# A state-space stage on one core: moved reads, sums and weight loads between the steps of a pair

## The chip, the cores and the metric

The kernel runs on one core of a Trainium2 chip. A core has five engines that each work through a list of their own: TensorE (PE, matrix products), VectorE (DVE), ScalarE (ACT), GpSimd (POOL) and SyncE (SP, which here starts every transfer). They wait for each other by semaphores. The metric is the time of one execution on the device in microseconds (us).

## The reference

Eight sequences of 256 tokens with 128 features pass through four Mamba layers, a feed-forward layer with weights and activations rounded to 4 bits in blocks of 16, an attention layer with 16 heads, and the feed-forward layer again, each with a layer norm ahead and a residual behind. The change touches the Mamba layers. One of them computes:

```python
xz = jnp.einsum('bld,ed->ble', x, in_w);  xi, z = jnp.split(xz, 2, axis=-1)
xc = silu(causal_conv4(xi, cw) + cb)                      # called u in the kernel
dt, Bm, Cm = jnp.split(jnp.einsum('bld,ed->ble', xc, xp_w), [8, 24], axis=-1)
delta = softplus(jnp.einsum('blr,dr->bld', dt, dtw) + dtb)
A = -jnp.exp(A_log)
# for each time t, over 256 channels d and 16 states s:
h = jnp.exp(delta_t[:, :, None] * A) * h + (delta_t * u_t)[:, :, None] * B_t[:, None, :]
y_t = jnp.einsum('bds,bs->bd', h, C_t) + u_t * D
out = jnp.einsum('bld,od->blo', y * silu(z), ow)
```

## The kernel before, in words

**Pairs and steps.** Two sequences form a pair. Four layers by four pairs of sequences give 16 pairs, n = 0 to 15, in the order of the layers (`lay(n) = n // 4`). A pair is worked in 16 steps k; each step does four of the 16 states for half of the channels and one sequence. With K = 16 n + k, a step is a chain over four engines:

- `inject(K)` (L518 to L543, products L539): TensorE multiplies a matrix that has B on diagonals (`b_diag`) with the transposed delta times u (`du_t`) into one of two halves of `acc`. It waits for the scan of K-2.
- `decays(K)` (L754 to L767): four exponentials of ScalarE, after the scan of K-4. Four buffers.
- `scans(K)` (L892 to L900): four running sums in time on VectorE. They need injection and decays.
- `products(K)` (L983 to L993): GpSimd multiplies the states with C. It writes one of three double buffers and waits until an earlier one is added up.
- `add_states(H)` (L557 to L570): TensorE adds the products of two steps (H = K // 2) onto y. One sum is two parts of 16 products of 64 x 256.

**What lies between.** Along with the steps of pair n the pair n+1 is made ready, and the in-projection and convolution of pair n+2. TensorE makes the combined projection (`xp`), transposes B (`bt`), makes the delta projection (`dt`), the skip product (`skip`), the output projection of the pair before (`out`), the gate projections (`z`), and transposes delta times u (`dut`). ScalarE copies their results out (`read_xp`, `read_bt`, `read_z`, `read_out`, `read_dut`) and makes softplus in three parts. VectorE does the gating (`gating`, L902) once all sums of a pair are there, behind the scans of step 4 of the next pair.

**What sets the order.** It is written out by hand: for each engine a loop over n and k with conditions on k says what stands behind or ahead of the step's own work. An engine runs its list strictly in that order.

**The ring.** All the results in between go through two banks of PSUM in turn. `Ring.plan` (L176 to L197) lists the uses in the order in which TensorE makes them; a use waits until the use two places before has been read. `dt` so waits for both copies of `read_bt`, and the `xp` that follows in pair 0 waits for what stood two places ahead of it.

**SyncE.** `c_store` and `b_store` write C and B to DRAM, `c_spread` loads C on all partitions, and `diagonals(G)` (L359 to L366) loads the matrix for the injections 4G to 4G+3 into one of two buffers. `weights(la)` (L316 to L324) starts the seven loads of a layer's weights.

**The start.** The weights of the feed-forward layer are rounded during the start, in steps that pass between GpSimd, VectorE and ScalarE (`ffn_weights`).

Of the kernel before, what the change touches and what calls it, by code (L numbers as in the profile page):

```python
# [156 lines left out]
class Ring:  # L157
# [18 lines left out]
    def plan(self, n):  # L176


        def use(kind, m):
            if 0 <= m < NPAIR:  # L180
                self.nth[kind, m] = len(self.order)
                self.order.append((kind, m))

        if n < 0:
            use("xi0", 0), use("xi1", 0), use("conv0", 0), use("conv1", 0)
            use("xp", 0), use("bt0", 0), use("bt1", 0), use("dt0", 0), use("dt1", 0), use("dut0", 0), use("dut1", 0)
            return
        use("xp", n + 1), use("bt0", n + 1), use("bt1", n + 1), use("dt0", n + 1), use("dt1", n + 1)
        if n == 0:
            use("z0", 0), use("z1", 0)  # L190
        use("out", n - 1)
        if n == NPAIR - 1:
            use("gate", n), use("up", n), use("down", n)
        use("z0", n + 1), use("z1", n + 1)
        use("dut0", n + 1), use("dut1", n + 1)
        use("xi0", n + 2), use("xi1", n + 2), use("conv0", n + 2), use("conv1", n + 2)
# [23 lines left out]
def mamba_stage(core, x, w_xi, w_z, w_xp, w_dt, w_out, chan, ident_in, c_rows, diag_rows, w_ffn):  # L220
# [3 lines left out]
    with ExitStack() as stage:  # L224
# [88 lines left out]
        with nc.Block(no_gpsimd_drain=True) as block:  # L313
            @block.sync
            def _(sp):
# [72 lines left out]
                for n in range(NPAIR):  # L388
                    diagonals(4 * n + 2)
                    if n + 1 < NPAIR:  # L390
                        c_store(n + 1)
                        c_landed(n + 1)
                        c_spread(n + 1, 0)
                    for g in range(1, SG):
                        diagonals(4 * n + 2 + g)
                        if g == 1:
                            b_store(n + 1)
                        if n + 1 < NPAIR:
                            c_spread(n + 1, g)
                    if n % PAIRS == 0 and lay(n) + 1 < DEPTH:  # L400
                        if n:
                            ring.wait_filled(sp, "out", n - 1)
                        weights(lay(n) + 1)

            @block.tensor
            def _(t):
# [181 lines left out]
                for n in range(NPAIR):  # L588
                    more, H = n + 1 < NPAIR, n * HSUMS
                    for k in range(SUBS):  # L590
                        inject(n * SUBS + k + 2)
                        if n == 0 and k == 0:
                            conv(1, range(CONV))
                        if k == 0 and n:
                            add_states(H - 2)
                        if k == 1 and n:
                            add_states(H - 1, [0])
                        if k == 2 and more:
                            xp(n + 1)
                        if k == 3 and more:  # L600
                            bt(n + 1)
                        if k == 3 and n:
                            add_states(H - 1, [1])
                        if k == 4:
                            if more:
                                dt(n + 1)
                            skip(n)
                            add_states(H, [0])
                        if k == 5:
                            add_states(H, [1])  # L610
                            add_states(H + 1, [0])
                        if k == 6:
                            add_states(H + 1, [1])
                            add_states(H + 2, [0])
                        if k == 7:
                            add_states(H + 2, [1])
                        if k == 8 and n:
                            out(n - 1)
                        if k == 8 and n == 0:
                            z(0, 0)  # L620
                            z(0, 1)
                        if k == 9 and more:
# [26 lines left out]
            def _(a):  # L649
# [132 lines left out]
                read_xp(0)  # L782
                read_bt(0)
                first_softplus(0)
                ffn_weights.quant.scalar_step(a, 0)
                first_softplus(1)
# [5 lines left out]
                for n in range(NPAIR):  # L792
                    more = n + 1 < NPAIR
                    for k in range(SUBS):
                        if k == 3 and more:
                            read_xp(n + 1)
                        if k == 4 and more:
                            read_bt(n + 1)
                        if k == 10 and n == 0:
                            read_z(0)  # L800
                        if k == 10 and n and not last_layer(n - 1):
# [7 lines left out]
                        if k == 1:  # L809
# [4 lines left out]
                            if n:  # L814
                                silu_gate(n)
                            nc.scalar.preload_act_table_set(EXP_LOG)
                        if k == 5 and more:
                            magnitude(n + 1, 0)
                            magnitude(n + 1, 1)
# [12 lines left out]
            def _(v):  # L832
# [97 lines left out]
                first_diagonals()  # L930
                softplus(0, 0)
                first_times_u(0)
                second_pad()
                softplus(0, 1)
                first_times_u(1)
                ffn_weights.quant.vector_round(v, 0)
                for n in range(NPAIR):
# [14 lines left out]
            def _(p):  # L952
# [43 lines left out]
                layer_weights(0)  # L996
                ffn_weights.pool_normal(p)
                ffn_weights.pool_dequant(p)
                second_diagonals()
                for n in range(NPAIR):  # L1000
# [1024 lines left out]
```

How the kernel before makes its waits and increments, by code:

```python
    def wait(self, eng, step, turn=0):  # L67
        eng.wait_ge(self.sem, self.value(step, turn))
# [2 lines left out]
def need(eng, sem, value):  # L71
    if not isinstance(value, int) or value > 0:
        eng.wait_ge(sem, value)
# [133 lines left out]
    def wait_filled(self, eng, kind, n):  # L208
        eng.wait_ge(self.s_full, self.nth[kind, n] + 1)
# [1 line left out]
    def wait_read(self, eng, kind, n):  # L211
        if kind[:2] == "dt":
            eng.wait_ge(self.s_delta, 2 * n + int(kind[2:]) + 1)
        elif kind[:4] == "conv":
            eng.wait_ge(self.s_u, 2 * n + int(kind[4:]) + 1)
        else:
            eng.wait_ge(*self.reader[kind, n])
# [116 lines left out]
                def c_landed(n):  # L334
                    sp.wait_ge(s_scr, 64 * (n + 1))
# [1 line left out]
                def c_spread(n, g):  # L337
                    if n:
                        sp.wait_ge(s_prod, (n - 1) * SUBS + 4 * g + 4)
                    rows = c_rows[n % 2, g * SG:(g + 1) * SG].rearrange("s e t -> s (e t)")
                    sp.dma_start(c_rep[:, g, :, :], rows.unsqueeze(0).broadcast_to([P, SG, PT])).then_inc(s_crep[g], 16)
# [1 line left out]
                def b_store(n):  # L343
                    if n >= NPAIR:
                        return
                    ring.wait_read(sp, "bt1", n)
                    if n < 2:
                        sp.wait_ge(s_rows0[n], 16)
                    else:
                        for half in s_bd:
                            sp.wait_ge(half, 16 * (2 * n - 3))
# [54 lines left out]
                def first_turn(p):  # L407
                    t.wait_ge(s_norm, p + 1)
                    for i in range(4):
```

## Time and profile before

| | us |
|---|---|
| median of 3 runs | 1072.09 |
| lowest, highest | 1070.75, 1073.25 |
| the profiled execution | 1072.09 |
| its span | 1070.4 |
| TensorE busy | 955.4 |
| VectorE busy | 911.6 |
| GpSimd busy | 760.8 |
| ScalarE busy | 753.7 |

The Mamba stage takes the span up to about 728 us; the rest is feed-forward, attention and feed-forward. Busy time is a sum over the span; engines overlap. The idle time in brackets in a time line is the time just before an operation, with the operation that ended it.

### The profile page before, as it was taken

To read this page: it belongs to the slowest core of one execution; us is meant where nothing else is said; L and a number is where in the kernel's file an instruction comes from. 1 tells how busy PE (TensorE), PEld (TensorE's weight loads), DVE (VectorE), ACT (ScalarE), POOL (GpSimd) and SP (SyncE) were. 2 spreads that over 40 slices of the span, in tenths; PEclk is the share of its full clock that TensorE was granted. 3 is DMA by queue.
4 is the path that set the end of the run, shared out by engine and by line. 5 is a ranking of instruction groups with operands and counts; after the bars stand their busy time and mean duration, and the time that the engine had idled before them with its cause. 6 is when DMAs were issued, how large, how long until landed. Compare 5 with 4: busy or idle time off the path is not lost. (4 is left out here: it accounts for less than half of the span.)

```text
span 1070.4 us, 29741 instructions
## 1 busy us (share of the span) xinstructions
PE 955.4 (89%) x11909; PEld 581.4 (54%) x11909; DVE 911.6 (85%) x1750; ACT 753.7 (70%) x1653; POOL 760.8 (71%) x426
## 2 busy tenths in 40 slices
PE   6799999999999999999999999884577999995675
PEld 2455555555555555555555556552354666663354
DVE  6789999998999999989999999988994666665994
ACT  5879898898898988988989879842331555544341
POOL 1698998999999989999899899992451232221352
PEclk9799999999999999999999999997988999997697
DMA  5745445454544454534544445305700201000001
GB/s 191 269 140 169 147 135 171 139 162 144 163 154 151 134 174 144 178 121 166 159 145 137 171 142 164 121 21 129 153 12 1 40 3 22 2 2 1 0 2 39
DMA packets 69208, 120.88 MB, mean 113 GB/s; under 512 B 40008, under 2 KB 51088, under 8 KB 60048
## 3 DMA queue, kind: packets, MB, share of 16 engines
q1 hardware_dynamic: 69072, 118.98, 35.5%
q8 instruction: 95, 1.56, 0.6%
q14 instruction: 41, 0.34, 0.1%
HBM read 111.10 MB, written 6.29 MB: 110 GB/s over the span
## 5 line engine op out<-in xcount | busy, mean ns | idle before, releaser
L898 DVE TENSOR_TENSOR_SCAN hid<-decay,acc 128x256 f32<-128x256 f32 x1024 | 604.6, 663 | 40.7 <-PE acc L539 40.4
L993 POOL TENSOR_TENSOR prod<-hid,c_rep 128x1024 f32<-128x1024 f32 x256 | 600.5, 2377 | 43.7 <-DVE hid L898 32.6
L765 ACT ACTIVATE decay<-delta,a_neg 128x255 f32<-128x255 f32 x1024 | 428.2, 501 | 47.6 <-DVE hid L898 47.4
L539 PE MATMUL acc<-b_diag,du_t 64*64 64x256 f32 x4096 | 273.0, 382 | 15.5 <-DVE hid L898 12.2
L567 PE MATMUL ring<-prod,ident 64*64 64x256 f32 x4096 | 255.5, 379 | 2.2 <-POOL prod L993 2.2
L539 PEld LDWEIGHTS acc<-b_diag,du_t 64*64 64x64 f32 x4096 | 147.9, 134 | 124.3 <-DVE hid L898 55.0
L567 PEld LDWEIGHTS ring<-prod,ident 64*64 64x64 f32 x4096 | 151.9, 133 | 83.4 <-issue 22.7
L1823 POOL TENSOR_SCALAR_AFFINE_SELECT att_probs<-att_probs 128x512 f32<-128x512 f32 x64 | 40.8, 637 | 110.7 <-ACT att_probs L1868 110.7
L1868 ACT ACTIVATE att_probs<-acc 128x384 f32<-128x384 f32 x128 | 55.8, 488 | 55.5 <-PE acc L1618 55.5
L444 PE MATMUL ring<-xpad,diag_cw 64*64 64x512 f32 x512 | 60.4, 588 | 0.1
L1616 PE MATMUL acc<-att_qk 17*128 17x256 f32 x256 | 53.6, 426 | 0.5 <-ACT att_probs L1868 0.4
L1315 PE MATMUL acc<-wdT,ffn_hqT 128*128 128x128 f32 (+1 forms) x192 | 31.6, 326 | 24.8 <-ACT ffn_hqT L1355 18.3
L1066 ACT ACTIVATE ffn_h_step<-ffn_h_step,ffn_minus_step 128x704 f32<-128x704 f32 x16 | 14.1, 882 | 55.2 <-DVE ffn_h_step L1060 55.2
L1052 POOL TENSOR_TENSOR ffn_h_value<-ffn_h,ffn_h_inv 128x704 f32<-128x704 f32 x16 | 23.6, 1474 | 41.1 <-DVE ffn_h_value L1075 30.8
L1608 PE MATMUL ring<-att_qk 17*128 17x256 f32 x256 | 47.1, 426 | 0.6 <-DVE att_qk L1764 0.6
L1297 PE MATMUL ring<-wgT,ffn_xqT 128*128 128x352 f32 x64 | 30.9, 571 | 14.9 <-ACT ffn_silu L1349 11.5
L1315 PEld LDWEIGHTS acc<-wdT,ffn_hqT 128*128 128x128 f32 (+1 forms) x192 | 28.1, 230 | 29.0 <-ACT ffn_hqT L1355 22.0
L1757 DVE TENSOR_REDUCE att_npk<-ring 128x2 f32<-128x512 f32 x64 | 43.6, 682 | 0.0
L1756 DVE TENSOR_REDUCE att_npk<-ring 128x2 f32<-128x256 f32 x64 | 27.0, 422 | 19.3 <-PE ring L1607 19.3
L1764 DVE TENSOR_TENSOR att_qk<-att_qk,acc 128x256 f32<-128x256 f32 x32 | 13.4, 419 | 28.6 <-PE acc L1644 28.6
L980 POOL TENSOR_TENSOR du<-delta,u 128x512 f32<-128x512 f32 x30 | 37.6, 1277 | 0.0
L1618 PE MATMUL acc<-att_qk 17*128 17x128 f32 x256 | 33.5, 269 | 0.0
(178 smaller groups left out, 1277.9 us busy)
## 6 DMA issues: line engine op xcount, KB each, us to landing
c_rep<-c_rows SPq DMA_DIRECT2D x64, 1024.0 KB, 4.8
b_diag<-diag_rows SPq DMA_DIRECT2D x62, 512.0 KB, 3.8
diag_rows<-zeros SPq DMA_DIRECT2D x2, 2048.0 KB, 12.3
att_qk<-in_pos_q SPq DMA_DIRECT2D x4, 768.0 KB
att_qk<-in_pos_k SPq DMA_DIRECT2D x4, 768.0 KB
att_qk<-att_dense SPq DMA_DIRECT2D x24, 64.0 KB
resid<-in_x SPq DMA_DIRECT2D x4, 256.0 KB, 3.1
c_rows<-bc SPq DMA_DIRECT2D x64, 8.0 KB, 1.5
```

What stands on the lines that cost most here:

```text
L444: last = nc.tensor.matmul(out[h * HALF:(h + 1) * HALF, :], diag_cw[rows, lay(n) % 2, h, k, :], xpad[rows, h, :, k:k + SEQ], start=(k == 0) ...
L539: last = nc.tensor.matmul(inj[m * HALF:(m + 1) * HALF, K % 2, at:at + HALF * SG], du_t[rows, n % 2, e, chans:chans + HALF], b_diag[rows, K ...
L567: last = nc.tensor.matmul(y[h * HALF:(h + 1) * HALF, at], ident[rows, rows], prod[rows, H % PRODS, h, s, :], start=False, stop=(H % HSUMS ...
L765: last = nc.scalar.activation(decay[:, K % DECAYS, s, 1:], delta[:, n % 2, h, e * SEQ + 1:(e + 1) * SEQ], ACT.Exp, scale=a_neg[:, lay(n) % ...
L898: last = nc.vector.tensor_tensor_scan(hid[:, K % HIDS, s, :], decay[:, K % DECAYS, s, :], rows[:, s, :], 0.0, ALU.mult, ALU.add)
L993: nc.gpsimd.tensor_tensor(prod[:, K // 2 % PRODS, h], hid[:, K % HIDS, :, :], c_rep[:, g, :, at], ALU.mult).then_inc(s_prod, 1)
L1315: last = nc.tensor.matmul(down_bank[:, i * P:(i + 1) * P], hqT[0:FK[j], k % 2, j, i * P:(i + 1) * P], core.wdT[0:FK[j], j, :], start=(j == ...
L1608: return nc.tensor.matmul(out[:, P:SPAN], q[:, P:], k, start=False, stop=True, skip_group_check=True)
L1616: nc.tensor.matmul(out[:, 0:SEQ], k[:, 0:P], q, start=True, stop=True)
L1757: last = nc.vector.tensor_reduce(npk[:, g % 2, 1, at], score_bank(u)[:, :, P:SPAN], AX, ALU.max, negate=True)
L1823: nc.gpsimd.affine_select(at, at, [[0, 4], [1, P]], ALU.is_ge, zero, base=0, channel_multiplier=-1).then_inc(s_causal, 1)
L1868: banks.read(nc.scalar.activation(probs[:, g % 3, js[i], 0:SPAN], banks.bank(f"t{i}", u)[:, 0:SPAN], ACT.Exp, scale=SCALE), f"t{i}", u)
```

## The change

Six moves, and no operation is added or left out:

- **SyncE:** `weights(lay(n) + 1)` of the first pair of a layer stands behind the first `c_spread` of the next pair, ahead of the other three groups; with it goes the wait for the output projection of the pair before.
- **TensorE:** the second half of the last sum of the pair before goes from step 3 to step 2; the sums H, H+1, H+2 are done whole in steps 5, 6, 7; the gate projections of pair 0 go from step 8 to step 1, with their place in the ring.
- **ScalarE:** `read_bt` goes behind the decays of step 4; the copies of the gate projections of pair 0 go from step 10 to step 3, ahead of `read_xp`; in the start `scalar_step` goes ahead of the first softplus.
- **VectorE:** in the start the rounding goes ahead of both softplus parts and the second padding behind them.
- **GpSimd:** in the start the second diagonals go ahead of the last operation on the feed-forward weights.

```diff
@@ Ring.plan
         if n < 0:
             ...
             use("xp", 0), use("bt0", 0), use("bt1", 0), use("dt0", 0), use("dt1", 0), use("dut0", 0), use("dut1", 0)
+            use("z0", 0), use("z1", 0)
             return
         use("xp", n + 1), use("bt0", n + 1), use("bt1", n + 1), use("dt0", n + 1), use("dt1", n + 1)
-        if n == 0:
-            use("z0", 0), use("z1", 0)
         use("out", n - 1)
@@ sync
                         c_spread(n + 1, 0)
+                        if n % PAIRS == 0 and lay(n) + 1 < DEPTH:
+                            if n:
+                                ring.wait_filled(sp, "out", n - 1)
+                            weights(lay(n) + 1)
                     for g in range(1, SG):
                         diagonals(4 * n + 2 + g)
                         if g == 1:
                             b_store(n + 1)
                         if n + 1 < NPAIR:
                             c_spread(n + 1, g)
-                    if n % PAIRS == 0 and lay(n) + 1 < DEPTH:
-                        if n:
-                            ring.wait_filled(sp, "out", n - 1)
-                        weights(lay(n) + 1)
@@ tensor
+                        if n == 0 and k == 1:
+                            z(0, 0)
+                            z(0, 1)
...
                         if k == 2 and more:
                             xp(n + 1)
+                        if k == 2 and n:
+                            add_states(H - 1, [1])
                         if k == 3 and more:
                             bt(n + 1)
-                        if k == 3 and n:
-                            add_states(H - 1, [1])
                         if k == 4:
                             if more:
                                 dt(n + 1)
                             skip(n)
-                            add_states(H, [0])
-                        if k == 5:
-                            add_states(H, [1])
-                            add_states(H + 1, [0])
-                        if k == 6:
-                            add_states(H + 1, [1])
-                            add_states(H + 2, [0])
-                        if k == 7:
-                            add_states(H + 2, [1])
+                        if k in (5, 6, 7):
+                            add_states(H + k - 5)
                         if k == 8 and n:
                             out(n - 1)
-                        if k == 8 and n == 0:
-                            z(0, 0)
-                            z(0, 1)
@@ scalar
                 read_bt(0)
+                ffn_weights.quant.scalar_step(a, 0)
                 first_softplus(0)
-                ffn_weights.quant.scalar_step(a, 0)
                 first_softplus(1)
...
                         if k == 3 and more:
+                            if n == 0:
+                                read_z(0)
                             read_xp(n + 1)
-                        if k == 4 and more:
-                            read_bt(n + 1)
-                        if k == 10 and n == 0:
-                            read_z(0)
...
                         decays(n * SUBS + k + 3)
...
+                        if k == 4 and more:
+                            read_bt(n + 1)
@@ vector
                 first_diagonals()
-                softplus(0, 0)
-                first_times_u(0)
+                ffn_weights.quant.vector_round(v, 0)
+                for e in range(2):
+                    softplus(0, e)
+                    first_times_u(e)
                 second_pad()
-                softplus(0, 1)
-                first_times_u(1)
-                ffn_weights.quant.vector_round(v, 0)
@@ gpsimd
                 ffn_weights.pool_normal(p)
+                second_diagonals()
                 ffn_weights.pool_dequant(p)
-                second_diagonals()
```

The lines of the changed kernel have numbers that are lower by 1 to 10. First ScalarE in steps 2 to 6 of a pair, before (L765 decays, L705 `read_xp`, L714 `read_bt`, L720 the first part of softplus; x4 is one group of decays):

```order
L816 ACT_TABLE_LOAD
L765 ACTIVATE decay<-delta,a_neg 128x255 x4
L705 ACTIVATE bc<-ring,ident_pair 128x2x2x64
L765 ACTIVATE decay<-delta,a_neg 128x255 x4
L714 ACTIVATE b_t<-ring 128x2x4x4 x2
L765 ACTIVATE decay<-delta,a_neg 128x255 x8
L720 ACTIVATE soft<-ring 128x512 x2
```

And after the change, at the same place:

```order
L806 ACT_TABLE_LOAD
L757 ACTIVATE decay<-delta,a_neg 128x255 x4
L697 ACTIVATE bc<-ring,ident_pair 128x2x2x64
L757 ACTIVATE decay<-delta,a_neg 128x255 x8
L706 ACTIVATE b_t<-ring 128x2x4x4 x2
L757 ACTIVATE decay<-delta,a_neg 128x255 x4
L712 ACTIVATE soft<-ring 128x512 x2
```

The copies into `b_t` have two groups of decays between them and the copy into `bc`, where there was one.

TensorE in steps 2 to 5 of a pair, before (L539 injection, L463 `xp`, L473 `bt`, L484 `dt`, L553 `skip`, L567 sums, where x8 is half of one):

```order
L539 MATMUL acc<-b_diag,du_t 64x256 x8
L463 MATMUL ring<-u,wx 64x256 x4
L539 MATMUL acc<-b_diag,du_t 64x256 x8
L473 MATMUL ring<-ident,bc 128x16 x4
L567 MATMUL ring<-prod,ident 64x256 x8
L539 MATMUL acc<-b_diag,du_t 64x256 x8
L484 MATMUL ring<-bc,wd 128x256 x4
L553 MATMUL ring<-u,diag_d 64x512 x4
L567 MATMUL ring<-prod,ident 64x256 x8
L539 MATMUL acc<-b_diag,du_t 64x256 x8
L567 MATMUL ring<-prod,ident 64x256 x16
```

And after the change:

```order
L538 MATMUL acc<-b_diag,du_t 64x256 x8
L462 MATMUL ring<-u,wx 64x256 x4
L566 MATMUL ring<-prod,ident 64x256 x8
L538 MATMUL acc<-b_diag,du_t 64x256 x8
L472 MATMUL ring<-ident,bc 128x16 x4
L538 MATMUL acc<-b_diag,du_t 64x256 x8
L483 MATMUL ring<-bc,wd 128x256 x4
L552 MATMUL ring<-u,diag_d 64x512 x4
L538 MATMUL acc<-b_diag,du_t 64x256 x8
L566 MATMUL ring<-prod,ident 64x256 x16
```

One half of a sum went ahead of an injection, another behind one; the rest keeps its order.

SyncE in pair 4, before, from the store of C to the first two of the seven weight loads:

```order
L332 DMA c_rows<-bc 16x2x64 x4
L341 DMA c_rep<-c_rows 128x2048
L366 DMA b_diag<-diag_rows 128x1024
L357 DMA diag_rows<-b_t 64x16x4 x2
L341 DMA c_rep<-c_rows 128x2048
L366 DMA b_diag<-diag_rows 128x1024
L341 DMA c_rep<-c_rows 128x2048
L366 DMA b_diag<-diag_rows 128x1024
L341 DMA c_rep<-c_rows 128x2048
L318 DMA wxi<-in_w_xi 128x256
L319 DMA ch<-in_chan 128x44
```

And after the change, from the same store:

```order
L331 DMA c_rows<-bc 16x2x64 x4
L340 DMA c_rep<-c_rows 128x2048
L317 DMA wxi<-in_w_xi 128x256
L318 DMA ch<-in_chan 128x44
L319 DMA wx<-in_w_xp 128x128
L321 DMA wd<-in_w_dt 9x256 x2
L322 DMA wz<-in_w_z 128x256
L323 DMA wo<-in_w_out 128x256
L365 DMA b_diag<-diag_rows 128x1024
L356 DMA diag_rows<-b_t 64x16x4 x2
L340 DMA c_rep<-c_rows 128x2048
```

The weight loads, and the wait that stands ahead of the first of them, are now ahead of three loads of `b_diag`, of the store of B and of three loads of C.

## Rows read from the trace of the kernel before

**Rows 1.** The page's head and its first part: busy us, share, instructions.

```profile
span 1070.4 us, 29741 instructions
...
PE 955.4 (89%) x11909; PEld 581.4 (54%) x11909; DVE 911.6 (85%) x1750; ACT 753.7 (70%) x1653; POOL 760.8 (71%) x426
```

**Rows 2.** Busy time by stretch, pair 4 from gating to gating.

```profile
core 0: us, PE busy (x) PEld busy (x) DVE busy (x) ACT busy (x) POOL busy (x), PEclk, DMA share, GB/s
...
221.95:264.83 42.88, 42.38 (x600) 24.41 (x596) 40.06 (x68) 37.88 (x85) 40.00 (x18) 1.00 0.51 162
```

**Rows 3.** Time line of TensorE, step 9: start, length, operation, count, [idle before].

```profile
107.27 1.09 PE L539 MATMUL acc<-b_diag,du_t 64*64 64x256 f32 x16 [0.50 <-DVE hid L898]
...
664.76 1.09 PE L539 MATMUL acc<-b_diag,du_t 64*64 64x256 f32 x16 [0.43 <-DVE hid L898]
```

**Rows 4.** Time line of VectorE, gating in pair 4.

```profile
221.95 1.22 DVE L907 TENSOR_TENSOR yg<-ring,gate 128x1024 f32<-128x1024 f32 x1 [0.36 <-PE ring L567]
```

**Rows 5.** Time line of ScalarE, pair 4, steps 3 to 5.

```profile
220.22 1.69 ACT L765 ACTIVATE decay<-delta,a_neg 128x255 f32<-128x255 f32 x4
221.81 0.26 ACT L714 ACTIVATE b_t<-ring 128x32 f32<-128x32 f32 x2
221.97 3.30 ACT L765 ACTIVATE decay<-delta,a_neg 128x255 f32<-128x255 f32 x8
```

**Rows 6.** Time line of TensorE, pair 4, steps 3, 4 and 8 to 10.

```profile
220.48 0.37 PE L473 MATMUL ring<-ident,bc 16*128 16x16 f32 x4
220.79 1.09 PE L567 MATMUL ring<-prod,ident 64*64 64x256 f32 x16
221.70 1.04 PE L539 MATMUL acc<-b_diag,du_t 64*64 64x256 f32 x16
222.67 1.13 PE L484 MATMUL ring<-bc,wd 9*128 9x256 f32 x8
...
233.51 1.98 PE L510 MATMUL ring<-yg,wo 128*128 128x512 f32 x4
235.99 1.09 PE L539 MATMUL acc<-b_diag,du_t 64*64 64x256 f32 x16 [0.50 <-DVE hid L898]
...
238.93 1.09 PE L539 MATMUL acc<-b_diag,du_t 64*64 64x256 f32 x16
```

**Rows 7.** Time line of TensorE, pair 1, step 3.

```profile
91.74 0.39 PE L473 MATMUL ring<-ident,bc 16*128 16x16 f32 x4 [0.85 <-ACT bc L705]
```

**Rows 8.** Time line of GpSimd, pair 4, products(5) to (8).

```profile
225.58 9.37 POOL L993 TENSOR_TENSOR prod<-hid,c_rep 128x1024 f32<-128x1024 f32 x4 [1.12 <-DVE hid L898]
```

**Rows 9.** Time line of SyncE's queue, pair 4.

```profile
226.75 0.34 SPq L366 DMA_DIRECT2D b_diag<-diag_rows  x1
...
254.66 0.43 SPq L318 DMA_DIRECT2D wxi<-in_w_xi  x1
...
257.23 0.45 SPq L324 DMA_DIRECT2D wo<-in_w_out  x1
```

**Rows 10.** The tile `b_diag`, all its loads.

```profile
DMA to landing us min/median/max: 3.7/3.8/7.3
```

**Rows 11.** Busy time by stretch in pair 0; columns as in rows 2.

```profile
44.00:46.00 2.00, 0.73 (x12) 0.33 (x4) 1.87 (x4) 2.00 (x6) 2.00 (x2) 1.00 0.79 324
...
48.00:50.00 2.00, 2.00 (x12) 1.11 (x14) 2.00 (x4) 2.00 (x7) 2.00 (x1) 0.50 0.06 11
...
54.00:56.00 2.00, 2.00 (x40) 1.28 (x36) 1.22 (x3) 2.00 (x5) 0.25 (x1) 0.93 0.15 18
```

**Rows 12.** Time line of TensorE, pair 0, steps 3 to 5.

```profile
43.33 1.09 PE L539 MATMUL acc<-b_diag,du_t 64*64 64x256 f32 x16
...
47.56 2.08 PE L484 MATMUL ring<-bc,wd 9*128 9x256 f32 x8 [0.45 <-ACT b_t L714]
...
53.04 1.66 PE L539 MATMUL acc<-b_diag,du_t 64*64 64x256 f32 x16
```

**Rows 13.** Time line of VectorE, the first scans.

```profile
31.73 7.20 DVE L898 TENSOR_TENSOR_SCAN hid<-decay,acc 128x256 f32<-128x256 f32 x12
```

## The prediction

> **What bounds the kernel now.** I read the page's first part, then the stretches, then the time lines of TensorE, ScalarE and SyncE over one pair, because the change moves work inside a pair. The page gives TensorE 89% of the span [rows 1]. The reader should not stop there: this is an average. In the stretch of one pair (221.95 to 264.83, 42.88 us) TensorE is busy 42.38 us, VectorE 40.06 and GpSimd 40.00 [rows 2]. So from the second pair to the fifteenth TensorE is the bound and the period of 42.88 us is its own work plus one idle gap of 0.50 us. That gap comes back at the same place in each of the 14 pairs from n=1 to n=14, 12 times with 0.50 us and twice with 0.43 (first 107.27, last 664.76) [rows 3]. It stands before the injection of step 9, where TensorE waits for the scan of step 9. VectorE's largest wait with a named place in the part that is moved is 0.36 us before the gating [rows 4]. Whatever makes TensorE wait longer in a pair is paid in full, 13 times; what only shifts its order inside a run of continuous work is paid nothing. In the last pair, and from about step 4 of pair 14, VectorE is the bound, because two long operations of TensorE (in-projection and convolution of pair n+2) are no longer issued.
>
> I name a step by k (0 to 15) and by pair n. In step k TensorE injects K = k+2, then does the extra work of that step.
>
> **Term 1: the read of B is put behind a group of decays (ScalarE).** Before, in pair 4: decays(6) run 220.22 to 221.8, the two copies into b_t start at 221.81, decays(7) and (8) follow at 221.97 [rows 5]. TensorE transposes B at 220.48, injects at 221.70 and starts the delta projection at 222.67 without an idle bracket [rows 6]. That projection writes the two banks from which b_t is copied, so it waits for both copies. After, decays(7) stand ahead of them. Two groups take 3.30 us [rows 5], so one takes 1.60 to 1.65 from start to start. The copies start at 221.81 + 1.60 = 223.4 and end at 223.7 (0.26 us for both). With about 0.05 us for the signal the delta projection starts at 223.75 instead of 222.67: 1.08 us late. Behind it on TensorE stand the skip product, injection(7) and everything else, so all of it moves by 1.08 us.
>
> Is ScalarE perhaps free earlier? Its chain in front is tied to the same convolution as TensorE's, since the activation of u waits for that, and decays(7) need only scan(3), finished at about 219.2. So no slack appears when the pair as a whole is later.
>
> What is saved against this is the 0.50 us gap at step 9: TensorE now comes later than the scan there. Its arrival was 235.99 - 0.50 = 235.49; it becomes 236.57. The scan of step 9 ends no later than before (about 235.9), as the gating, below, starts earlier and injections (7) to (10) still come ahead of the scans that take them, by 0.5 us or more. Net per pair: 1.08 - 0.50 = 0.58 us. For n=2 to 13, 12 pairs: 7.0 us. In n=1 ScalarE has one more activation; TensorE waits there 0.85 us for the copy of the projection [rows 7]. By the same steps the delta projection moves by about 1.27, net 0.8. In n=14 VectorE is the bound from step 4 on, and it gains the 0.36 us of its wait. Term 1: 7.0 + 0.8 - 0.4 = **+7.4 us**. The lower bound of the loss per pair is 0 (the copies are not late), the upper is a whole decay group, 1.65 us, or 1.2 net of the gap less what signal delays take: 0 to 17 us in all; I take the sum, because each of its pieces has a row.
>
> **Term 2: state sums in whole pieces (TensorE).** Half a sum goes from step 3 to 2, and three sums go from halves in steps 4 to 7 to wholes in 5 to 7. The count of multiplications is the same, and what stands ahead of injection(6) is the same too, so its 221.70 stays. The sum of the last states ends one injection and one transpose earlier, so the gating's 0.36 us wait goes [rows 4]. On a bound TensorE that brings nothing, except in n=14. The price is that sum 0 of a pair ends at about 228.6 and not 227.4, and GpSimd's product(6), which would start at 225.58 + 2.34 = 227.9 [rows 8], starts 0.7 us later. GpSimd waits 1.12 us in this pair just before [rows 8], and has 2.9 us idle over the pair [rows 2]; the transposes of du at step 11 have over 4 us to spare. **0 us**, bounds -0.4 and +0.7 a pair.
>
> **Term 3: the weights of the next layer are issued at the head of pairs 0, 4 and 8 (SyncE).** Before, they were the last thing of the pair: the first at 254.66, the last of seven at 257.23, ended 257.68, 3.05 us with the gaps [rows 9]. Now they stand ahead of the load of the third group's diagonal matrix, which is taken by injection(12) at step 10. In pairs 4 and 8 SyncE also waits, ahead of the first of the seven, until TensorE has written the output projection of the pair before, which is at step 8. Before, the diagonal load was issued at 226.75 [rows 9], twelve us ahead of its use at 238.93 [rows 6]. After: the projection starts at 233.51, takes 1.98 [rows 6], ends at 235.49, and by term 1 at 236.57. Plus 0.06 for the signal, plus 3.05 for seven issues: the load is issued at 239.68. It lands 3.7 us at least, 3.8 in the median, 7.3 at most after issue [rows 10]: 243.5. Injection(12) would start at 238.93 + 0.58 = 239.51. TensorE, VectorE and ScalarE then all stand for 243.5 - 239.5 = 4.0 us, and since TensorE has no idle time to give back later, all of it stays. Queued behind the waiting SyncE are also the store of B's diagonals, the loads for the next pair and the next diagonal load; followed in the same way the latter lands at about 250.5, five us ahead of its injection. With a little for the weights still in flight I take 4.2 us a pair, twice: **+8.4 us**; bounds 3.9 and 7.5 each. In pair 0 there is no such wait and the seven issues fit in the time in which SyncE waits for injection(7) anyhow: 0.
>
> The Trainium skill (DMA: Bandwidth & Descriptors, section Queues, rings and completion order) says that an engine consumes the descriptors of one ring in their order. By that rule the diagonal load stands behind what is left of some 0.5 MB of weights on SyncE's ring and would land nearer to the maximum than to the median. The row of the landing times has both ends; no diagonal load of this trace that stood behind seven weight loads was urgent.
>
> **Term 4: the granted clock.** In 44 to 46 us TensorE worked 0.73 of 2.00 us, and in 48 to 50 it was granted half speed (1.2 GHz) although it then worked without a gap [rows 11]. It was back at full speed (2.4 GHz) by 54 to 56, so it stayed down for about 7 us. An injection took 1.66 us there against 1.04 to 1.09 at 2.4 GHz, the delta projection 2.08 against 1.13 [rows 6, 12]. In term 3 TensorE stands still for 4 us at a stretch, longer than it did there before the clock fell. Half speed over 3.5 to 7 us, part of it in the gap itself, costs 0 to 3.4 us; I take 2 each: **+4 us**. The gap of 1.1 us of term 1 is hardly longer than that of 0.85 us at 91.7 [rows 7], which left the clock alone (0 from this).
>
> **Term 5: the start and pair 0.** VectorE rounds the feed-forward weights before the softplus, ScalarE's step for it goes into a wait of 1.4 us, GpSimd makes the second diagonals first. The first scan now starts at 31.73 right behind the rounding [rows 13]; after, the chain through du_t and the injection ends at about 31.1: -0.6. The gate projections of pair 0 go from step 8 (1.98 us of TensorE at 2.4 GHz) to step 1, into a stretch where TensorE waits. But the projection of pair 1 now needs their banks copied, and ScalarE does that behind decays(5): injection(5) at 46.5 and not 43.3. If the clock falls as before, injection(7) starts at 54.4 and not 53.04 [rows 12], TensorE then has 1.1 us less to do up to step 9: about +0.6. If it does not fall, -1.3. **0 us**, bounds -1.6 and +1.5.
>
> **Sum.** 7.4 + 0 + 8.4 + 4 + 0 = 19.8 us on an execution of 1072.1 us (span 1070.4 [rows 1] and 1.7 around it), which is also the median of the three runs: 1091.9. I forecast **1091 us**.
>
> **Rivals.**
> A. Only term 1 holds: the late diagonal load is covered (it would have to need over 4 us less, or the output projection would have to be written earlier). 1072 + 7.4 = 1080. Against it: twelve us of lead become minus four, by rows. 12%.
> B. Only terms 3 and 4 hold: the b_t copies find ScalarE free or the delta projection was not really ready at 222.67. 1072 + 12 = 1084. For it: the page shows ScalarE at 70%. Against it: its four rows show no gap there. 9%.
> C. The change pays: neither wait appears, the 0.6 us of the start stays, the clock does not fall in pair 0, and the idle 0.50 us of the step-9 gap closes because the gating starts 0.36 us earlier, 13 times 0.36 at most. The place is steps 4 to 9 and it decides if the delta projection starts by 223.0 (half of the gap). 1072 - 0.6 - 1.3 - 4.7 = 1065.5, or 1070 if only the start gains. 6%.
> D. The diagonal loads land near the maximum and the clock stays down 7 us each time: 1072 + 7.4 + 2 x 7.5 + 2 x 3.4 = 1101. 8%.
> The forecast, both waits with or without the clock's part (1088 to 1095), keeps 65%.
>
> For this kernel 0.2% is 2.1 us, about what its measurement can tell from no change. Faster: C without its weak half, 4%. Within 0.2%: 4%, the rest of C and mishaps of A. Slower: 92%. The range goes from A to between the forecast and D: 1080 to 1098.
>
> **What would show it.** In the profile of the changed kernel: the period of pairs 2, 3, 6, 7 is 43.46 us; the delta projection has an idle bracket of about 1.1 us released by ScalarE's b_t copies and the gap of step 9 is gone; gating has no wait; in pairs 4 and 8 the injection of step 10 has an idle bracket of about 4 us released by the b_diag transfer, with granted half speed behind it; pair 0 reaches step 9 within 1.5 us of before. The forecast is wrong if the period stays at 42.9 (term 1), or if pairs 4 and 8 last as long as their neighbours (terms 3, 4).

## The result and the profile after

The changed kernel takes 1125.7 us in the median of four runs (1118.4 to 1128.5) against 1071.9 for the kernel before: a ratio of 1.049, 95% interval 1.044 to 1.054. The direction was forecast; the size was not: +20 us were expected and +54 came, outside the stated range. The profiled execution took 1122.0 us.

The head of the changed kernel's page, the counterpart of [rows 1]:

```profile
span 1120.3 us, 29741 instructions
...
PE 980.6 (88%) x11909; PEld 594.6 (53%) x11909; DVE 918.3 (82%) x1750; ACT 755.2 (67%) x1653; POOL 761.1 (68%) x426
```

The same instructions, but TensorE is busy 25 us longer with them. Busy stretches by pair of the changed kernel, pair 2 and pair 3 from gating to gating, against [rows 2] (us, then busy time of TensorE, its weight loads, VectorE, ScalarE, GpSimd; the third number from the end is the granted clock):

```profile
142.41:185.84 43.43, 42.25 (x596) 24.68 (x594) 40.21 (x68) 37.82 (x85) 40.58 (x19) 1.00 0.47 149
185.84:230.98 45.14, 43.95 (x596) 25.36 (x594) 40.40 (x69) 37.95 (x85) 39.99 (x19) 0.96 0.44 142
```

Pair 2 lasts 43.43 us, the forecast 43.46. Pair 3 does the same work with the same gap and lasts 1.7 us more, and that is its granted clock: 0.96. The time line of TensorE in these two pairs, steps 4 and 5, against [rows 6] (start, length, operation, [idle before]):

```profile
144.82 1.13 PE L483 MATMUL ring<-bc,wd 9*128 9x256 f32 x8 [1.18 <-ACT b_t L706]
145.88 1.09 PE L552 MATMUL ring<-u,diag_d 64*64 64x512 f32 x8
146.79 1.04 PE L538 MATMUL acc<-b_diag,du_t 64*64 64x256 f32 x16
...
188.26 1.13 PE L483 MATMUL ring<-bc,wd 9*128 9x256 f32 x8 [1.19 <-ACT b_t L706]
189.32 1.84 PE L552 MATMUL ring<-u,diag_d 64*64 64x512 f32 x8
190.92 1.95 PE L538 MATMUL acc<-b_diag,du_t 64*64 64x256 f32 x16
```

The delta projection waits 1.18 or 1.19 us for the b_t copies. In pair 2 what follows runs at full speed (2.4 GHz); in pair 3 the clock falls to half 1.3 us after the gap, and the skip product and the injection take 1.84 and 1.95 instead of 1.09 and 1.04. There are 14 such gaps from pair 1 to 14 (2.04 us in pair 1, 1.18 to 1.21 in the others); behind 11 of them the clock fell within 1.8 us of the end of the gap, behind three (144.8, 377.0, 516.8) it did not.

The rest of the step is as forecast. ScalarE in pair 4, where decays(6) and (7) now run on ahead of the copies, against [rows 5]:

```profile
229.69 3.29 ACT L757 ACTIVATE decay<-delta,a_neg 128x255 f32<-128x255 f32 x8
232.88 0.27 ACT L706 ACTIVATE b_t<-ring 128x32 f32<-128x32 f32 x2
```

SyncE and TensorE in pair 4, steps 8 to 10, against [rows 9] and the last row of [rows 6]:

```profile
249.45 0.35 SPq L317 DMA_DIRECT2D wxi<-in_w_xi  x1
...
251.94 0.45 SPq L323 DMA_DIRECT2D wo<-in_w_out  x1
252.48 0.36 SPq L365 DMA_DIRECT2D b_diag<-diag_rows  x1
```

```profile
256.69 1.98 PE L538 MATMUL acc<-b_diag,du_t 64*64 64x256 f32 x16 [4.33 <-DMA b_diag<-diag_rows]
258.42 3.29 PE L566 MATMUL ring<-prod,ident 64*64 64x256 f32 x32
```

The diagonal load is issued behind the weights and TensorE stands for 4.33 us (4.39 in pair 8); 4.2 was the forecast. The injection behind it runs at half speed (1.98, the sum 3.29 instead of 1.91). From its issue (252.48 in pair 4) the load took 4.1 us to land in both pairs, near the median of 3.8 in [rows 10] and not near the maximum of 7.3, where the prediction placed it from the order of the descriptors.

Where 49.9 us of span in the two profiled executions come from: 3.1 lie ahead of the gating in pair 1 (93.22 before, 96.36 after); 46.8 between there and the last gating (630.2 against 677.0); nothing behind that (347.0 in both). Of the 46.8, some 7.3 are the b_t gap net (13 times 0.56), 8.7 the two gaps of the diagonal load, and 31 are left. They fit the 58 us of half speed in this stretch, where the kernel before had none: at full speed the same work takes half of that, 29 us less.

### The profile page after: what moved, and what is told of

The parts are those of the page before. It is cut to its first block and busy times, and to the rows that moved or that the text cites. A ratio compares the mean times of both kernels' runs of the same rounds, so it can differ in the third digit from the quotient of the medians.

```text
span 1120.3 us, 29741 instructions
## 1 busy us (share of the span) xinstructions
PE 980.6 (88%) x11909; PEld 594.6 (53%) x11909; DVE 918.3 (82%) x1750; ACT 755.2 (67%) x1653; POOL 761.1 (68%) x426
## 3 DMA queue, kind: packets, MB, share of 16 engines
q8 instruction: 95, 1.56, 0.5%
## 5 line engine op out<-in xcount | busy, mean ns | idle before, releaser
L984 POOL TENSOR_TENSOR prod<-hid,c_rep 128x1024 f32<-128x1024 f32 x256 | 599.9, 2369 | 100.5 <-PE ring L566 53.6
L538 PE MATMUL acc<-b_diag,du_t 64*64 64x256 f32 x4096 | 283.6, 394 | 17.8 <-DMA b_diag<-diag_rows 8.7
L566 PE MATMUL ring<-prod,ident 64*64 64x256 f32 x4096 | 259.7, 387 | 2.2 <-POOL prod L984 2.2
L538 PEld LDWEIGHTS acc<-b_diag,du_t 64*64 64x64 f32 x4096 | 156.3, 138 | 133.1 <-issue 64.7
L566 PEld LDWEIGHTS ring<-prod,ident 64*64 64x64 f32 x4096 | 156.4, 138 | 88.0 <-issue 27.5
L1607 PE MATMUL acc<-att_qk 17*128 17x256 f32 x256 | 53.6, 426 | 0.5 <-ACT att_probs L1859 0.4
L1748 DVE TENSOR_REDUCE att_npk<-ring 128x2 f32<-128x512 f32 x64 | 43.7, 682 | 0.0
L483 PE MATMUL ring<-bc,wd 9*128 9x256 f32 x128 | 20.5, 437 | 19.8 <-ACT b_t L706 19.8
```

Of the source, the lines that this page charges most:

```text
L538: last = nc.tensor.matmul(inj[m * HALF:(m + 1) * HALF, K % 2, at:at + HALF * SG], du_t[rows, n % 2, e, chans:chans + HALF], b_diag[rows, K ...
L566: last = nc.tensor.matmul(y[h * HALF:(h + 1) * HALF, at], ident[rows, rows], prod[rows, H % PRODS, h, s, :], start=False, stop=(H % HSUMS ...
L984: nc.gpsimd.tensor_tensor(prod[:, K // 2 % PRODS, h], hid[:, K % HIDS, :, :], c_rep[:, g, :, at], ALU.mult).then_inc(s_prod, 1)
L1607: nc.tensor.matmul(out[:, 0:SEQ], k[:, 0:P], q, start=True, stop=True)
L1748: last = nc.vector.tensor_reduce(npk[:, g % 2, 1, at], score_bank(u)[:, :, P:SPAN], AX, ALU.max, negate=True)
```

## The experiments

The theory, C: a gap of 1.2 us on an otherwise full TensorE brings the granted clock down behind it, and that costs more than the gap. The rival, S: the sums done whole hold GpSimd back (its product waits for TensorE's sum 53.6 us in all in the changed kernel, and is idle 43.7 us for all reasons together in the kernel before). "Last gating" below is the start of the last gating in the profiled execution, 723.4 for the kernel before: it leaves out the later stages, which vary by themselves (see the end). Ordinary pairs are those from 2 to 12 but 4 and 8.

**bt_only.** The kernel before with one move:

```diff
-                        if k == 4 and more:
-                            read_bt(n + 1)
                         ...
                         decays(n * SUBS + k + 3)
                         ...
+                        if k == 4 and more:
+                            read_bt(n + 1)
```

> The kernel before with the b_t copies put behind the decays of step 4, and nothing else. Theory C (clock): TensorE waits for the copies in every pair, and after most of these gaps the granted clock falls to half for a while, which costs more than the gap. Here the gap: the delta projection used to start with no wait; the half sum that stood ahead of injection(6) is still there, so the gap is again about 1.2 us. Expected: pairs without a fall of the clock last 43.4 us, most pairs have a fall and last about 45 us, total +25 to +35 us, about 1102. Rival S (sums): the gap costs only its own 0.6 us a pair net and the rest of the loss of the changed kernel comes from the sums done whole, for which GpSimd waits 53.6 us in all: then this run is at +7 to +9, about 1080.

Measured: 1098.9 us (1094.1 to 1102.6), ratio 1.023 (1.018 to 1.028). Ordinary pairs and pairs 4 and 8 last 43.44 or 45.1 us, about every second one each. Three stretches of 3 us of this kernel: behind the gap in pair 2, with the gap in pair 3, and behind the gap in pair 3:

```profile
141.60:144.60 3.00, 3.00 (x52) 1.84 (x48) 2.94 (x6) 3.00 (x7) 2.38 (x1) 1.00 0.61 246
182.00:185.00 3.00, 1.82 (x24) 1.03 (x20) 3.00 (x5) 3.00 (x11) 2.21 (x1) 1.00 0.25 52
185.00:188.00 3.00, 3.00 (x28) 1.41 (x24) 2.59 (x5) 3.00 (x8) 2.36 (x1) 0.52 0.74 306
```

The first and the last lie at the same place of their pair and TensorE is full in both, with 52 products at full speed and 28 at half. The clock fell behind 7 of the 14 gaps here, where most were expected. One move of two small copies brings half of the whole loss, without any sum being moved: S does not explain it. The single moves do not add up to the whole: this one costs 27 us, the weight loads 12 and the start 2 (both below), the sums nothing that shows in a total, and the changed kernel loses 54. By an estimate some 12 of the 13 us between lie in the clock: behind the b_t gaps it is at half speed for 24 us here and for 48 in the changed kernel, half of which is lost. Why it falls more often there is open.

**after_bt_back.** The changed kernel with `read_bt` back ahead of the decays of step 4 (the same diff the other way).

> The changed kernel with the b_t copies back ahead of the decays of step 4. Theory C: the gaps at the delta projection and nearly all falls of the clock are gone; what stays is 3 us of the start, two gaps of 4.4 us in pairs 4 and 8 with a fall of the clock each: 1072 + 3 + 9 + 4 to 7 = 1088 to 1091. Pairs elsewhere last 42.9. Rival S: the whole sums cost most, so it stays above 1105.

Measured: 1093.6 us (1086.0 to 1095.3), 1.016 (1.010 to 1.022). Ordinary pairs last 42.68 us, 0.2 less than before; from pair 1 on the clock falls only behind the two gaps of the diagonal load. The last gating is at 735.9. The whole sums stand in this kernel and its pairs are faster than before, so S is out; in sums_only (below), which has the whole sums alone, GpSimd's product is idle 39.8 us in all, less than before. The total is above the forecast's upper end since the stages behind took 356 us here instead of 347.

**after_fed.** The changed kernel with injection(6) of a pair issued twice, same operands, same result:

```diff
-                    for q in range(2):
+                    for q in ((0, 1, 0, 1) if K % SUBS == 6 and n + 1 < NPAIR else (0, 1)):
```

> The changed kernel, with the 16 products of 64 x 256 of injection(6) issued twice in every pair but the last, with the same operands and the same result: 0.9 us of TensorE work are added in the place where it waits for the b_t copies, so the wait shrinks from 1.2 to about 0.3 us and nothing on TensorE ends earlier. Theory C: the clock stays up in ordinary pairs, which last 43.4 us, and the kernel with more work is faster by 15 to 25 us: 1100 to 1108. Rival S, or any theory in which the lateness itself costs: no gain, 1120 to 1128, or more.

Measured: 1101.3 us (1099.6 to 1108.2), 24 us less than the changed kernel, with more work. TensorE in pair 3, step 4:

```profile
185.10 1.13 PE L483 MATMUL ring<-bc,wd 9*128 9x256 f32 x8 [0.32 <-ACT b_t L706]
186.16 1.09 PE L552 MATMUL ring<-u,diag_d 64*64 64x512 f32 x8
187.07 1.04 PE L538 MATMUL acc<-b_diag,du_t 64*64 64x256 f32 x16
```

The gap is 0.32 us instead of 1.19, all ordinary pairs last 43.43 or 43.44, the same as the changed kernel's pairs without a fall, and none has a fall. (In pair 1 the gap is longer from the beginning, 1.18 us are left of it, and there the clock fell.) So the lateness of the copies costs 0.56 us a pair, and the rest of what a pair lost is the clock: this is the run that separates the two.

**after_skip_first.** The same gap, filled with work that is needed anyhow:

```diff
+                            skip(n)
                             if more:
                                 dt(n + 1)
-                            skip(n)
```

> The changed kernel with the skip product ahead of the delta projection in step 4 of every pair. The copies stay late. Theory C: the skip product's 0.9 us fill the gap, 0.3 us are left, no fall of the clock in ordinary pairs, which last 42.7 us or less: the whole loss but those of pairs 4 and 8 and of the start is gone, about 1092, against 1101 of after_fed, where the same gap was filled with work that is not needed. If a late copy costs by itself, pairs stay at 43.4 or above.

Measured: 1086.8 us (1085.2 to 1087.7), 1.013 (1.010 to 1.016), better than forecast. The pair in its step 4, pair 5:

```profile
273.37 1.09 PE L538 MATMUL acc<-b_diag,du_t 64*64 64x256 f32 x16
274.49 1.09 PE L552 MATMUL ring<-u,diag_d 64*64 64x512 f32 x8
275.65 1.13 PE L483 MATMUL ring<-bc,wd 9*128 9x256 f32 x8
```

No idle bracket is left here, ordinary pairs last 42.68 us, though the copies are as late as in the changed kernel. From the injection of step 4 to that of step 5 it is 3.45 us (273.37 to 276.82), as in sums_only (below, 3.44), where the second of them waits for a scan: the late copy is hidden in that time. So a late copy costs nothing by itself if TensorE has something else to do ahead of it: 39 us of the 54 are undone by this one exchange.

**weights_only** and **weights_behind.** The kernel before with the weight loads as in the changed kernel; and with the same loads and the same wait behind the first diagonal load and the store of B:

```diff
                         diagonals(4 * n + 2 + g)
                         if g == 1:
                             b_store(n + 1)
+                            if n + 1 < NPAIR and n % PAIRS == 0 and lay(n) + 1 < DEPTH:
+                                if n:
+                                    ring.wait_filled(sp, "out", n - 1)
+                                weights(lay(n) + 1)
```

> The kernel before with only the weight loads of the next layer issued at the head of pairs 0, 4 and 8. Both theories: one gap of 4.3 us at step 10 of pairs 4 and 8, and half speed behind it. 2 x 4.3 + 2 x 2 to 3.5 = +13 to +16, about 1086. If the half speed comes only together with the b_t gap it is +8.7, 1081.

> The kernel before with the weight loads of the next layer, and their wait, moved up in pairs 0, 4 and 8 as in the changed kernel, but behind the first diagonal load and the store of B's diagonals. Theory: only the diagonal load behind the wait cost time; no gap at step 10, total 1072, within 2 us. Rival: the wait of SyncE in itself, or 0.5 MB of transfers at that time, delays the next loads, +5 to +12 as in weights_only.

Measured: weights_only 1083.8 us (1080.4 to 1088.3), 1.010 (1.007 to 1.012), with pairs 4 and 8 at 49.5 and 48.8 us instead of 42.9: the gap (4.09 in pair 4) and 1.8 to 2.5 of half speed each. weights_behind 1072.2, ratio 1.000 (0.998 to 1.003). SyncE and TensorE of weights_behind in pair 4:

```profile
227.06 0.34 SPq L366 DMA_DIRECT2D b_diag<-diag_rows  x1
...
235.83 0.34 SPq L318 DMA_DIRECT2D wxi<-in_w_xi  x1
```

```profile
236.30 1.09 PE L539 MATMUL acc<-b_diag,du_t 64*64 64x256 f32 x16 [0.50 <-DVE hid L898]
...
239.24 1.09 PE L539 MATMUL acc<-b_diag,du_t 64*64 64x256 f32 x16
```

The last row is the injection of step 10, the one that had the gap of 4.09 us in weights_only. SyncE waits just as long and moves the same bytes at the same time, and nothing is lost. What cost time was the one transfer that stood behind the wait and had twelve us of lead.

**start_only** and **start_pool_back.** The start of the changed kernel alone; and the same with GpSimd's two operations in the order of before.

> The kernel before with only the start changed (rounding ahead of the softplus on VectorE, step of the rounding ahead on ScalarE, second diagonals ahead on GpSimd). Port theory: VectorE's products of two tiles take 2.9 us instead of 1.2 (first diagonals) and 2.2 instead of 0.8 (du) because GpSimd works on two tiles at the same time, and the first scan starts at 33.7 instead of 31.7; total +2 us if the clock of pair 0 falls in the same way. Rival (order theory, that of the prediction): the longer times belong to the other changes, the first scan starts at 31.1, total -0.6.

> start_only with GpSimd's two operations in the order of before (last operation on the feed-forward weights, then second diagonals). Port theory: VectorE's first diagonals take 1.2 us again and not 2.9, its rounding ends 1.3 to 1.7 us earlier, and GpSimd's operation still falls on VectorE's du, of which one part stays long (2.2 us). First scan at about 32.3. If the long times had another cause than GpSimd working at that moment, the first diagonals stay at 2.9 us.

Measured: start_only 1074.4 us, 1.002 (1.001 to 1.004), first scan at 33.79 against 31.73 in [rows 13]. start_pool_back has a single run: first scan at 34.12 (its total of 1079.1 says little). VectorE and GpSimd in the start of start_only:

```profile
21.51 2.93 DVE L868 TENSOR_TENSOR b_diag<-ident_pair,b_t 128x1024 f32<-128x1024 f32 x1
...
27.66 2.15 DVE L882 TENSOR_TENSOR du<-delta,u 128x256 f32<-128x256 f32 x2
```

```profile
21.12 2.23 POOL L969 TENSOR_TENSOR b_diag<-ident_pair,b_t 128x1024 f32<-128x1024 f32 x1 [0.30 <-ACT b_t L714]
27.11 2.10 POOL L1079 TENSOR_TENSOR ffn_deq<-prod,ffn_w_scale 128x1120 f32<-128x1120 f32 x1 [3.76 <-DVE prod L1074]
```

And of start_pool_back:

```profile
21.59 1.22 DVE L868 TENSOR_TENSOR b_diag<-ident_pair,b_t 128x1024 f32<-128x1024 f32 x1
...
26.29 3.86 DVE L882 TENSOR_TENSOR du<-delta,u 128x256 f32<-128x256 f32 x2
```

```profile
25.73 2.10 POOL L1079 TENSOR_TENSOR ffn_deq<-prod,ffn_w_scale 128x1120 f32<-128x1120 f32 x1 [4.84 <-DVE prod L1074]
27.79 2.08 POOL L969 TENSOR_TENSOR b_diag<-ident_pair,b_t 128x1024 f32<-128x1024 f32 x1
```

The long times go where GpSimd's operation goes: with it away from the first diagonals these take 1.22 us, and the two products of du, now beside two operations of GpSimd, take 3.86 instead of 0.76. The first scan was expected at 32.3: I had GpSimd meet one product of du and not both. VectorE's operation ends about its own length behind the end of GpSimd's each time: 24.44 behind 23.35 with 1.22 us of its own; 29.81 behind 29.21 with 0.76 for both products; 30.15 behind 29.87 with half of that for the second. That reads as waiting for GpSimd's to end rather than as running slower. The Trainium skill (SBUF — State Buffer, section SBUF: two separate sides) says that VectorE with two inputs in SBUF (the on-chip memory of these tiles) and a GpSimd operation that reads SBUF contend for one pair of ports, which whoever starts first holds for its whole instruction. The trace agrees with that rule, for the scans too, which take one input from PSUM and stay at 0.66 us beside GpSimd.

**sums_only, sums_fill, sums_fill_z, half_fill_z.** What the moves of the sums can give, on the kernel before. sums_only takes only the change's sums. sums_fill adds:

```diff
                         if k == 8 and n:
                             out(n - 1)
+                            add_states(H + 3, [0])
...
                         if k == 10:
-                            add_states(H + 3)
+                            add_states(H + 3, [1] if n else [0, 1])
```

sums_fill_z adds the gate projections of pair 0 at step 1 as in the change. half_fill_z is sums_fill_z with the halves of steps 4 to 7 as before; only the last half sum is at step 2.

> The kernel before with only the sums done whole in steps 5 to 7 and the last half sum at step 2. Theory: the gap at step 9 shrinks from 0.50 to 0.27 us since the gating no longer waits; a pair lasts 42.68 and not 42.88 us, 13 of them: -2.6 us, 1069.7. Rival S (GpSimd's later products cost): slower than before by 0.5 us or more a pair.

> As sums_only, and the first half of the sum of step 10 goes to step 8 behind the output projection, into the gap of step 9. If TensorE's own work bounds a pair (42.38 us of 42.88), the gap closes and a pair lasts 42.4: -0.5 x 13 = -6.2 us, 1066. If the scans of VectorE bound these steps instead, no more than sums_only: 1069.7.

> As sums_fill, with the gate projections of pair 0 at step 1 as in the changed kernel. Their 2 us fill a wait of TensorE, but the projection of pair 1 then waits for their copies. By the difference of the gating of pair 1 between the runs so far, 2 us less up to there, if the clock falls alike: 1064. If the clock falls differently in pair 0, up to 3 us either way.

> The kernel before with three moves: the last half sum of a pair at step 2, the first half of the sum of step 10 at step 8, the gate projections of pair 0 at step 1. In sums_fill the remaining gap of 0.27 us stands before the injection of step 5, since the half sum of step 4 was gone; here it stays in step 4. Theory (TensorE's own work bounds a pair): no gap of TensorE is left in pairs 2 to 13, a pair lasts 42.4 us, total -6 to -8 us against before, about 1065. If the scans bound steps 4 to 9 as well, a pair stays at 42.68 and the total at 1068.

Measured: sums_only 1075.6 us (ratio 1.002, 0.999 to 1.005), sums_fill 1070.5 (0.999, 0.997 to 1.002), sums_fill_z 1069.2 (0.998, 0.996 to 1.001), half_fill_z 1064.4 (0.9925, 0.990 to 0.995). The first three have pairs of 42.68 us and are not told apart from before by their totals. The total of sums_only is above its forecast of 1069.7: its last gating comes at 719.1 in the profile, 4.4 us ahead of before, but the stages behind took 353.3 us instead of 347. For sums_fill the expectation of 42.4 was wrong, since the gap of step 9 that it fills had gone with the move of sums_only already. What is left in both is a gap before the injection of step 5, here of sums_only and then of sums_fill:

```profile
177.18 1.09 PE L539 MATMUL acc<-b_diag,du_t 64*64 64x256 f32 x16 [0.27 <-DVE hid L891]
...
179.85 1.09 PE L539 MATMUL acc<-b_diag,du_t 64*64 64x256 f32 x16 [0.27 <-DVE hid L892]
```

With no half sum in step 4 TensorE is early there and waits for the scan of step 5. half_fill_z puts it back, and this is its stretch from 100 to 600 us:

```profile
100.00:600.00 500.00, 499.99 (x6996) 290.97 (x6992) 473.24 (x794) 448.37 (x991) 479.48 (x223) 1.00 0.47 154
```

No gap of TensorE is left, a pair lasts 42.19 us, and this kernel beats both: 7.8 us under the kernel before.

## Why the prediction was wrong

- **What bounds the kernel:** right. half_fill_z shows it best: with all gaps closed a pair lasts as long as TensorE is busy, 42.19 us.
- **Term 1, the b_t copies:** right in mechanism and size. A gap of 1.18 us against 1.08, pairs without a fall of 43.43 against 43.46, 7.3 us against 7.4. The signal took longer than the 0.05 us of the sum: in pair 4 the copies end at 233.15 and the projection starts at 233.40.
- **Term 2, the sums:** 0 us a pair was forecast, -0.2 measured (42.68 against 42.88, in sums_only). What missed: the earlier end of the gating's wait was said to bring nothing on a bound TensorE. In sums_only the gap of 0.50 us at step 9 is gone, and one of 0.27 has come before the injection of step 5, as no half sum stands ahead of it any more. That the earlier gating is what closed the first is likely, since the scans up to step 9 come behind it, but no run has it alone. (The expectation of sums_only had the right size and the wrong place.)
- **Term 3, the diagonal load:** right: 4.33 and 4.39 us against 4.2, 8.7 in all against 8.4.
- **Term 4, the clock:** this is the step that failed. The prediction priced it for the two gaps of term 3 only, 4 us, and set it to 0 for term 1, on the ground that a gap of 0.85 us in pair 1 had left the clock alone [rows 7]. 1.19 us is 0.3 us more, and the clock fell behind 11 of 14 such gaps. Measured: 58 us of half speed between the gating in pair 1 and the last one, about 31 us. The two gaps that were priced have 6.8 and 3.4 us of it, about 5 us of loss against 4; the rest stands behind the b_t gaps. after_fed and after_skip_first show that the gap and not the late copy is what does it. That the clock of the bound engine can fall where the engine has stood idle was in [rows 11]; one gap that did no harm was taken for a rule about a longer one, and no upper end was set to it. With 1.7 us, the price of the shortest fall, for each of 14 pairs, case D would have stood at 1125. The trace of before would not have given this price either. It has gaps as long and longer from 679 us on, up to the end of pair 15, where TensorE is less busy (40.7 us of the 49 from 675 to 724), and the clock stayed at full speed behind each of these:

```profile
681.53 1.09 PE L539 MATMUL acc<-b_diag,du_t 64*64 64x256 f32 x16 [1.22 <-DVE hid L898]
...
707.34 1.09 PE L539 MATMUL acc<-b_diag,du_t 64*64 64x256 f32 x16 [1.61 <-DVE hid L898]
...
721.39 1.96 PE L567 MATMUL ring<-prod,ident 64*64 64x256 f32 x32 [2.18 <-POOL prod L993]
```

- **Term 5, the start:** 0 forecast, with -0.6 for the first scan; +2.1 for the first scan measured (33.79 against 31.73) and +3.1 up to the gating in pair 1. The step missed that VectorE's operations would now stand beside GpSimd's, which start_only shows for the first scan. The 3.1 can't be put down to it in full: the gating in pair 1 comes at 88.0 to 94.8 us in the kernels with the start of before and at 92.4 to 96.4 in those with the new one, with different falls of the clock in pair 0. By the medians start_only costs 2.3 us. What the move of the gate projections gives by itself is not settled: from sums_fill to sums_fill_z, which differ in it alone, the gating in pair 1 goes from 90.8 to 90.0 us, but the start is 0.7 us apart as well.
- **Rivals:** none of A to D happened. The truth was D's sign with another cause: D let the clock fall behind the two diagonal loads only, where it fell behind 11 of the b_t gaps as well.

## What to carry to other kernels

On a kernel bound by TensorE ask of every new wait on it how long it stands idle in one piece, and give the clock a price of its own: here 1.2 us of idle time cost 0.6 us by themselves and, in 11 of 14 pairs of the changed kernel and 7 of 14 of bt_only, a further 1.7 to 3.3 us. A wait that can't be removed is mended by putting independent work of the same engine ahead of it (the skip product ahead of the delta projection gave back 39 us). And a load may be moved behind a wait only if every transfer queued behind it can bear the wait: the same wait one place further down cost nothing.

## What the runs showed of the hardware that was not expected

- In the changed kernel a gap of 1.18 to 1.21 us, in most pairs the only one in over 40 us of continuous work, was followed by half speed in 10 of 13 cases, and the one of 2.04 us in pair 1 was too, for 3.4 us in most and 6.8 in three; in bt_only (1.18 to 1.23 us) it was 7 of 14. One of 1.01 us in pair 1 of after_skip_first was followed by half speed, one of 0.85 in the kernel before [rows 7] was not. Gaps of 0.27 to 0.50 us in every pair never were. Length alone does not pick the cases: the gaps of 1.22, 1.61 and 2.18 us shown above had no fall behind them, though in bt_only the counterpart of the first of them had one (703.43, 1.56 us for the injection). What picks them is open.
- VectorE's product of two SBUF tiles took 2.9 instead of 1.2 us beside GpSimd.
- The stages behind the last gating take 347 or 348 us in seven of the 14 profiled executions and 351 to 358 in the other seven, and it is in these seven that the clock falls as the attention stage begins. Busy stretches of 17.1 us, 115.7 us behind the last gating, of sums_fill_z and then of the kernel before:

```profile
834.80:851.90 17.10, 16.29 (x119) 9.27 (x120) 7.03 (x19) 5.45 (x13) 4.40 (x6) 0.50 0.06 8
```

```profile
839.10:856.20 17.10, 17.10 (x220) 10.89 (x219) 10.70 (x27) 9.27 (x22) 5.70 (x8) 1.00 0.16 31
```

The first is at half speed throughout and does 119 products where the other does 220. The times of the kernel before fit this: of the 35 that were taken beside start_only to sums_fill_z, 28 are at 1070.4 to 1073.7 us and 7 at 1077.1 to 1080.1. None of the seven has a trace, so it is not shown that they are the same effect. Totals of one kernel so differ by up to 10 us without any edit, and a comparison of the pairs in the trace tells a change of 2 us that the totals don't.
